# Attention with the operand loads spread over its steps, the row transfers on the SP queue, and the constants loaded before the wait for the projection's stores

### What is the reference?

```python
x = L0_attn_x                      # 2 x 2048 tokens, 256 features
xn = _layernorm(x, axis=-1)
x = x + state_space_layer(xn) + product_key_layer(xn)
xn = _layernorm(x, axis=-1)
x = x + _L1_attn_ref(xn, ...) + _L1_ffn_ref(xn, ...)

def _L1_attn_ref(x, Wq, bq, Wk, bk, Wv, bv, Wo, bo):      # 16 heads of 16
    Q, K, V = x @ Wq + bq, x @ Wk + bk, x @ Wv + bv
    Q, K = _rope_pair(Q, K)
    ...
    scores = jnp.einsum('bhqd,bhkd->bhqk', Q, K)
    scores = jnp.where(causal, -jnp.inf, scores)
    attn = jax.nn.softmax(scores / jnp.sqrt(jnp.float32(HEAD_DIM)), axis=-1)
    ctx = jnp.einsum('bhqk,bhkd->bhqd', attn, V)
    return ctx @ Wo + bo

def _L1_ffn_ref(h, ...):           # mixture of 8 experts, top 1, capacity 640
    ...
```

### What does the change do?

The three loads of constants (masks, Wo, the output bias) move from the start of attention into route, ahead of its wait for the projection's stores. The small row transfers go from GpSimd's queue to SyncE's. The 13 loads of a group, group 1 included, are issued while the group before it runs, load n when n of that group's steps are done, with the terms of Q and K in alternation. GpSimd is left with the scatters, the wait for the constants, and the additions of the bias.

```diff
...
 
         rows = ctx.enter_context(nc.sbuf_tensor("rows", [P, TILES, D], F32))
         scatter_at = ctx.enter_context(nc.sbuf_tensor("scatter_at", [P, TILES], I32))
+        wo = ctx.enter_context(nc.sbuf_tensor("wo", [P, DC, D], F32))
         with ExitStack() as c2:
             logits = c2.enter_context(nc.sbuf_tensor("logits", [P, TILES, EXPERTS], F32))
             places = Places(nc, sem, inp, c2)
             norm_project(nc, sem, inp, res, rows, ident, rowsT, v_pad, logits, places)
             operands = Operands(nc, sem, ahead, rowsT, v_pad)
-            route(nc, sem, logits, weight, gather_at, scatter_at, places, operands, identb)
+            route(nc, sem, logits, weight, gather_at, scatter_at, places, operands, identb, inp, wo)
         with ExitStack() as c3:
-            wo = c3.enter_context(nc.sbuf_tensor("wo", [P, DC, D], F32))
-            attention(nc, sem, inp, res, operands, rows, scatter_at, moe_in, wo, ident, identb)
+            attention(nc, sem, res, operands, rows, scatter_at, moe_in, ident, identb)
             ahead.close()
             ctxt = rows[:].rearrange("p t d -> p (t d)").rearrange("p (g t c) -> p g t c", g=BATCH * HG, c=HPG * HD)
             experts = Experts(nc, sem, inp, ahead, moe_in)
...
         self.k = sb("k", [P, 2, HPG, SEQ], BF16)
         self.v = sb("v", [P, 2, KT, HPG * VCOLS], F32)
         self.g_in = [sem(f"op_g_in{s}") for s in range(2)]
-        self.ones = sem("op_ones")
+        self.masks = sb("masks", [P, 2, P], F32)
+        self.bo = sb("bo", [P, D], F32)
+        self.ones, self.w_ok = sem("op_ones"), sem("op_w_ok")
         self.per_group = 16 * (2 * TERMS + 1)
 
+    def load_constants(self, sp, inp, wo):
+        for t, src in ((self.masks, inp["c_masks"]), (wo, inp["Wo"]), (self.bo, inp["bo"].broadcast_to((P, D)))):
+            sp.dma_start(t[:], src).then_inc(self.w_ok, 16)
+
+    def moves(self, g, s):
+
+        out = []
+        for n in range(TERMS):
+            for t, parts, dst in ((0, PARTS_Q, self.q), (1, PARTS_K, self.k)):
+                src = self.rowsT[t, parts[n], bass.ds(g * HPG * HD, HPG * HD), :].rearrange("(h d) s -> d h s", d=HD)
+                out.append((dst[n * HD:(n + 1) * HD, s], src))
+        out.append((self.v[:, s], self.v_pad[bass.ds(g, 1), :, :, :].rearrange("a p t c -> p (a t) c")))
+        return out
+
     def load(self, sp, g, s):
-
-        for t, parts, dst in ((0, PARTS_Q, self.q), (1, PARTS_K, self.k)):
-            for n, part in enumerate(parts):
-                src = self.rowsT[t, part, bass.ds(g * HPG * HD, HPG * HD), :].rearrange("(h d) s -> d h s", d=HD)
-                sp.dma_start(dst[n * HD:(n + 1) * HD, s], src).then_inc(self.g_in[s], 16)
-        sp.dma_start(self.v[:, s], self.v_pad[bass.ds(g, 1), :, :, :].rearrange("a p t c -> p (a t) c")).then_inc(self.g_in[s], 16)
+        for dst, src in self.moves(g, s):
+            sp.dma_start(dst, src).then_inc(self.g_in[s], 16)
 
 
 class Places:
...
             sp.dma_start(t[:], self.inp[name]).then_inc(self.ok, 16)
 
 
-def route(nc, sem, logits, weight, gather_at, scatter_at, places, operands, identb):
+def route(nc, sem, logits, weight, gather_at, scatter_at, places, operands, identb, inp, wo):
 
 
     TE = TILES * EXPERTS
...
         with nc.Block() as block:
             @block.sync
             def _(sp):
+                operands.load_constants(sp, inp, wo)
                 for stored, value in places.stores:
                     sp.wait_ge(stored, value)
                 sp.nop().then_inc(free, 1)
...
     return units
 
 
-def attention(nc, sem, inp, res, operands, rows, scatter_at, moe_in, wo, ident, identb):
+def attention(nc, sem, res, operands, rows, scatter_at, moe_in, ident, identb):
 
 
 
...
         ctxt = rows[:].rearrange("p t d -> p (t d)").rearrange("p (g t c) -> p g t c", g=G, c=HPG * HD)
         q, k, v = operands.q, operands.k, operands.v
         prob = sb("prob", [P, RING, HPG, BLK])
-        masks = sb("masks", [P, 2, P])
+        masks, bo, w_ok = operands.masks, operands.bo, operands.w_ok
         masksb = sb("masksb", [P, 2, P], BF16)
         mask_k, mask_q = masksb[:, 0, :], masksb[:, 1, :]
         peak = sb("peak", [P, HPG, SUB, QT])
...
         mrow = sb("mrow", [P, BLK], BF16)
         o = sb("o", [P, BLK])
         inv = sb("inv", [P, SUB, HPG])
-        bo = sb("bo", [P, D])
         pS = c.enter_context(nc.psum_tensor("at_pS", [P, 2, 2, BLK], F32))
         pM = c.enter_context(nc.psum_tensor("at_pM", [P, 2, BLK], F32))
         pR = c.enter_context(nc.psum_tensor("at_pR", [P, BLK], F32))
         pO = c.enter_context(nc.psum_tensor("at_pO", [P, BLK], F32))
-        names = ("w_ok", "masks_ok", "m_made", "m_left", "neg_ok", "row_made", "row_ok", "row_in",
+        names = ("masks_ok", "m_made", "m_left", "neg_ok", "row_made", "row_ok", "row_in",
                  "s_made", "p_ok", "pv", "o_ok", "turned", "inv_ok", "ctx_ok", "relay", "clean", "sent")
-        (w_ok, masks_ok, m_made, m_left, neg_ok, row_made, row_ok, row_in,
+        (masks_ok, m_made, m_left, neg_ok, row_made, row_ok, row_in,
          s_made, p_ok, pv, o_ok, turned, inv_ok, ctx_ok, relay, clean, sent) = (sem("at_" + n) for n in names)
         g_in, G_IN = operands.g_in, operands.per_group
         with nc.Block() as block:
             @block.sync
             def _(sp):
-                for t, src in ((masks, inp["c_masks"]), (wo, inp["Wo"]), (bo, inp["bo"].broadcast_to((P, D)))):
-                    sp.dma_start(t[:], src).then_inc(w_ok, 16)
-                sp.wait_ge(g_in[0], G_IN)
-                operands.load(sp, 1, 1)
-                with sp.Fori(1, ROUNDS) as rnd:
+                def place(n, it):
+                    sp.wait_ge(row_ok, n + 2)
+                    sp.nop().then_inc(relay, 1)
+                    s, qt = it // QT % 2, it % QT
+                    for h in range(HPG):
+                        sp.dma_start(q[MROW:MROW + 1, s, h, qt * BLK:(qt + 1) * BLK], mrow[32 * h:32 * h + 1, :]).then_inc(row_in, 16)
+
+                def section(rnd, s, more):
+                    if more:
+                        for n, (dst, src) in enumerate(operands.moves(rnd * 2 + s + 1, 1 - s)):
+
+                            sp.wait_ge(pv, (rnd * 2 + s) * PER + RING + n)
+                            sp.dma_start(dst, src).then_inc(g_in[1 - s], 16)
+                    for it in range(4 * s + AHEAD, 4 * s + AHEAD + (QT if more else QT - AHEAD)):
+                        place(rnd * ITEMS + it, it)
+
+                for it in range(AHEAD):
+                    place(it, it)
+                with sp.Fori(0, ROUNDS - 1) as rnd:
                     for s in range(2):
-
-                        sp.wait_ge(pv, (rnd * 2 + s - 1) * PER + RING)
-                        operands.load(sp, rnd * 2 + s, s)
+                        section(rnd, s, True)
+                section(ROUNDS - 1, 0, True)
+                section(ROUNDS - 1, 1, False)
 
             @block.gpsimd
             def _(pool):
-
-                def place(n, it):
-                    pool.wait_ge(row_ok, n + 2)
-                    pool.nop().then_inc(relay, 1)
-                    s, qt = it // QT % 2, it % QT
-                    for h in range(HPG):
-                        pool.dma_start(q[MROW:MROW + 1, s, h, qt * BLK:(qt + 1) * BLK], mrow[32 * h:32 * h + 1, :]).then_inc(row_in, 16)
-
 
                 for t in range(TILES):
                     pool.indirect_dma_start(moe_in, bass.IndirectOffsetOnAxis(ap=scatter_at[:, t:t + 1], axis=0),
                                             rows[:, t, :], None).then_inc(sent, 16)
-                for it in range(AHEAD):
-                    place(it, it)
-                with pool.Fori(0, ROUNDS - 1) as rnd:
-                    for it in range(AHEAD, AHEAD + ITEMS):
-                        place(rnd * ITEMS + it, it)
-                for it in range(AHEAD, ITEMS):
-                    place((ROUNDS - 1) * ITEMS + it, it)
                 pool.wait_ge(w_ok, 48)
                 for t in range(TILES):
                     nc.gpsimd.tensor_tensor(res[:, t, :], res[:, t, :], bo[:], ALU.add)
```

### Where does the old version spend its time?

The page is one execution under the profiler, slowest core; times in us unless marked ns, Lnnn a source line. Parts: engine busy times, 40 slices in busy tenths (PEclk is TensorE's granted clock), DMA queues, the critical chain, the costliest instruction groups (busy, mean ns, idle before and its releaser), DMA issues. The chain is left out here.

```text
span 2280.2 us, 34044 instructions
## 1 busy us (share of the span) xinstructions
PE 1976.2 (87%) x10814; PEld 1050.9 (46%) x10814; DVE 1430.8 (63%) x3991; ACT 925.3 (41%) x1172; POOL 385.5 (17%) x355
## 2 busy tenths in 40 slices
PE   4989997999977736999969999799999998999990
PEld 4445554677764421333323333233333326777770
DVE  7468884788867966777757877577777822101012
ACT  3014333423303330465636666465656682222210
POOL 4000000444443555010100000010101041000005
PEclk7999999999988965799989999899999999999995
DMA  4200000000004477005050040405040003131305
GB/s 139 93 1 0 0 0 0 1 1 1 0 5 164 126 144 168 1 2 66 2 66 2 12 56 6 62 2 66 2 66 1 1 1 116 60 118 62 120 12 159
DMA packets 60384, 108.51 MB, mean 48 GB/s; under 512 B 12240, under 2 KB 43216, under 8 KB 57424
## 3 DMA queue, kind: packets, MB, share of 16 engines
q1 hardware_dynamic: 51664, 92.93, 17.5%
q0 software_dynamic: 8576, 13.78, 2.2%
HBM read 70.62 MB, written 35.91 MB: 47 GB/s over the span
## 5 line engine op out<-in xcount | busy, mean ns | idle before, releaser
L1761 DVE TENSOR_REDUCE at_peak<-at_pM 128x1 f32<-128x512 f32 (+3 forms) x1120 | 711.8, 672 | 247.1 <-PE at_pM L1608 139.1
L1711 ACT ACTIVATE at_prob<-at_pS 128x1024 f32<-128x1024 f32 (+3 forms) x640 | 550.1, 897 | 348.1 <-PE at_pS L1634 193.7
L1608 PE MATMUL at_pM<-op_k,op_q 96*128 96x512 bf16 (+3 forms) x1280 | 432.9, 369 | 62.1 <-ACT at_masksb L1700 33.9
L1634 PE MATMUL at_pS<-op_q,op_k 97*128 97x512 bf16 (+3 forms) x1280 | 361.0, 353 | 21.6 <-issue 20.0
L1608 PEld LDWEIGHTS at_pM<-op_k,op_q 96*128 96x128 bf16 x1280 | 118.4, 99 | 447.4 <-DVE at_peak L1761 370.3
L1648 PE MATMUL at_pO<-at_prob,op_v 128*17 128x512 f32 (+3 forms) x2560 | 301.5, 538 | 7.6 <-issue 7.6
L1573 POOL DMA_DIRECT2D op_q<-at_mrow x128 | 61.2, 485 | 898.8 <-ACT at_mrow L1719 893.5
L884 POOL TENSOR_TENSOR pk_prod<-pk_a,pk_ex 128x2048 f32<-128x2048 f32 x32 | 116.4, 3636 | 487.2 <-DVE pk_a L979 473.7
L1634 PEld LDWEIGHTS at_pS<-op_q,op_k 97*128 97x128 bf16 x1280 | 116.1, 99 | 126.0 <-ACT at_prob L1711 36.6
L1974 PE MATMUL me_pO<-ex_w,me_h 128*128 128x256 f32 x640 | 139.6, 380 | 0.6 <-ACT me_h L1995 0.6
L1964 PE MATMUL me_pH<-me_xT,ex_w 128*128 128x320 f32 x512 | 139.2, 433 | 0.6 <-DVE me_xT L2012 0.6
(11 more groups left out here) (230 smaller groups left out, 2401.3 us busy)
## 6 DMA issues: line engine op xcount, KB each, us to landing
ex_w<-in_w SPq DMA_DIRECT2D x16, 1024.0 KB, 10.0
split_rows<-pj_parts SPq DMA_DIRECT2D x32, 384.0 KB, 3.3
op_q<-split_rows SPq DMA_DIRECT2D x48, 256.0 KB, 9.2
op_k<-split_rows SPq DMA_DIRECT2D x48, 256.0 KB, 19.5
moe_in<-ss_zeros SPq DMA_DIRECT2D x20, 256.0 KB, 3.1
ex_xe<-moe_in SPq DMA_DIRECT2D x8, 640.0 KB, 4.5
moe_out<-me_eo POOLq DMA_DIRECT2D x8, 640.0 KB, 10.3
v_padded<-pj_vp SPq DMA_DIRECT2D x32, 136.0 KB, 3.0
```

The lines of the kernel that those rows point to most:

```text
L1608: last = nc.tensor.matmul(bank, q[0:MROW, s, h, i * P:(i + 1) * P], k[0:MROW, s, h, ch * BLK:ch * BLK + width], start=True, stop=ch < qt)
L1634: last = nc.tensor.matmul(pS[:, pair, x, r * P:], k[0:ROWS, s, h, kt * P:(kt + 1) * P], q[0:ROWS, s, h, qt * BLK + r * P:(qt + 1) * BLK], ...
L1711: nc.scalar.activation(prob[:, step % RING, pair * 2:pair * 2 + 2, r * P:], pS[:, pair, :, r * P:], ACT.Exp, scale=HD ** -0.5).then_inc(p_ ...
L1761: nc.vector.tensor_reduce(peak[:, heads[0]:heads[0] + n, qs, ch], pM[:, bank_of(it, u), 0:n * width].rearrange("p (h k) -> p h k", h=n), A ...
```

### What were the times without the change?

| | |
|---|---|
| median of 3 runs | 2284.0 us (2283.55 to 2285.7) |
| the profiled execution, its own time | 2281.86 us |
| span of its trace | 2280.2 us |
| mean granted TensorE clock | 0.931 |
| PE busy | 1976.2 us (87%) |
| DVE busy | 1430.8 us (63%) |
| ACT busy | 925.3 us (41%) |
| POOL busy | 385.5 us (17%) |

### What was expected?

Attention was taken as bound by TensorE, with VectorE's maxima beside it. Gains of 31 us at the turns and 2 at the start, less 1 for bias additions, make 32 us: 2284.0 to 2252 us, range 2241 to 2270 (8 in 10).

### Faster or slower?

| | before | after |
|---|---|---|
| median | 2284.82 us (2283.55 to 2285.7, 4 runs) | 2248.73 us (2246.26 to 2251.61, 4 runs) |
| span of the trace | 2280.2 us | 2244.6 us |
| PE busy | 1976.2 us | 1969.8 us |
| POOL busy | 385.5 us | 324.5 us |
| mean granted clock | 0.931 | 0.938 |

A forecast was written before the change was run, and what follows sets the result against it.

The forecast's parts named there:

- What costs is that the burst and the turn meet: Attention's loop turns: groups 2 and 4 lose 21.1 and 19.6 us; where 13 loads meet straight code, TensorE stays busy.
- What waits is the fetch of instructions: At the loop's turn: the jump's instruction fetch queues behind 13 transfers issued at once; spread, behind one or two.
- The clock at half beside the empty engine: Where the loop turns back: TensorE busy 2.98 us of 10, DMA engines full, its clock at half.
- 31 us back at the turns: Spreading the loads over 13 steps regains 31 of 40.7 us, leaving some 5 us at each of two turns.
- 2 us at the start: Start of attention: constants sent first end TensorE's 5.0 us wait for masks, partly only moved; 2 us gained.
- 1 us lost to the bias additions beside the maxima: Start of attention: GpSimd's bias additions, moved there beside VectorE's maxima, may cost 1 us.
- The row transfers off the path: Attention's row transfers were not on the path, as GpSimd idled until each row was made; no gain counted.
- The way to slower that was named: Spread loads still cost the turn's whole loss; rows wait in SyncE's queue, 1 us per group: 2290 us; slower: 0.03.

### Why was the prediction right, and which of its terms were off?

The forecast was 2252 us (2241 to 2270) and the median came out at 2248.73 us. The main cause is that before, 13 operand loads, issued at once at a group's start, were in flight when TensorE's loop turned back for its next instructions. The first item behind each of the two turns took 31.15 and 27.63 us before and 17.75 and 17.65 us after. That is 23.4 of the 35.6 us between the spans. That the sum came so close is in part luck: it had 7.6 us too much for these two items, and against that 2.8 us too little for the start of attention, a loss of 1 us that did not occur, and no term for 7.4 us that turned up elsewhere, 2.8 of them in stretches that vary as much from trace to trace.

- **What costs is that the burst and the turn meet: right.** With the loads issued at once and the row transfers on GpSimd as before (only the constants early, group 1's loads later and the order of Q and K changed) the kernel took 2281.76 us, the time of the kernel before. With one wait changed in that form, so that the loads are spread, it took 2252.8 us. With the loads at once but five steps later, and the row transfers on SyncE's queue, it took 2254.91 us.
- **What waits is the fetch of instructions: borne out by the traces, though no run changed the fetch alone.** Before, TensorE stood 10.8 and 4.5 us at the first turn with no semaphore to wait for, the second time between two matmuls that have no wait between them. The profile's DMA view counts packets of instructions apart, on two queues. All 28 such holes over 0.3 us in attention, in eight traces, end 1.5 to 2.1 us after a packet of one of them, q8, has ended. At a turn with the burst ahead of it that packet started 5.7 to 7.4 us into the first hole, and without a burst ahead 0.0 to 1.0 us into it. That q8 brings TensorE's instructions is read from this fit. The Trainium skill, page "Runtime: NRT & Kernel Launch", section "Instruction fetch mechanics", says that a taken branch whose target isn't already held makes a fetch by DMA that the engine has to wait for. The traces agree: with no load in flight TensorE still stood 3.5 and 2.6 us at the two turns, and where the loop is left, with a burst in flight, it had no such hole.
- **The clock at half beside the empty engine: rightly read, and it follows the holes.** Behind each hole at the first turn, before and after, the granted clock was 0.52 to 0.56 over stretches of 4 to 5 us, and about 2.7 of the 13.4 us saved at the first turn are work that ran longer beside the holes.
- **31 us back at the turns: too much.** It was 23.4 us, with 2.6 us in the items right behind. The figure had been sized as the whole difference between groups less what spread loads would still cost. The loss had been taken as what groups 2 and 4 had over group 3, 40.7 us, and about 5 us a turn was left for spread loads that keep the engines busy. That reason was wrong. With no load in flight the items at the turns still took 17.2 and 17.6 us, so the 6 us over the 11.30 us of straight code are the turn's own: 3.5 and 2.6 us of hole, and the rest work at the lower clock (granted 0.80 and 0.71 over the item, 1.00 in straight code). Also, the first item of an even group takes longer than that of an odd one even where the loop is left, 11.30 against 9.63 us, mostly because TensorE waits there 0.70 us for VectorE and 0.81 us for ScalarE before it goes on; no spreading could win that.
- **2 us at the start: too little.** The reason for the 2 us was that part of the 5.0 us would only be moved. Nearly all of the wait for the constants went, 4.8 us; putting the constants back made the stretch 5.4 us longer than in the changed kernel. They go out between 829.5 and 830.8 us, ahead of the first operand load at 831.52 us, and TensorE starts 32.4 us behind that load, where before the loads were in 31.5 us behind the first. So some 0.9 us were moved.
- **1 us lost to the bias additions beside the maxima: it wasn't there.** GpSimd's additions ran from 888.5 to 910.3 us beside the maxima, and the first three row copies stand 20.78 and 31.93 us apart both before and after.
- **The row transfers off the path: right, but their place on SyncE's queue isn't idle.** With the loads spread and the rows back on GpSimd's queue, attention took 914.1 us from first to last output copy, against 913.8 us. But with all loads again issued at once and nothing else undone, the kernel took only 2255.28 us, because SyncE stood at the group's last row and so began the burst 5.1 us behind the group's boundary (the copy of its last item's output), as TensorE came over the turn. With that row sent behind the burst it took 2296.12 us. So the change holds two remedies for one loss, and either alone gives most of it: against 2281.76 us, the rows on SyncE's queue alone give 26 us and the spreading alone 29 us.
- **The way to slower that was named**, rows held up in SyncE's queue behind loads, did not occur in the changed kernel, and its second items of groups 1, 3 and 5 took 22.3 us. It is real in the order with the last row behind the burst: there TensorE got the row 26 us after its issue, and three items lost some 3.8 us each.

Bursts away from a turn have a small cost of the same kind. With the burst five steps later, one item of group 0 took 39.93 in place of 36.49 us, behind a hole of 1.94 us; with the burst alone put back, one item of group 1 took 39.36 in place of 36.49 us, behind a hole of 1.44 us. Both ended 1.6 to 1.8 us after a packet of q8, and TensorE then ran 3 to 4 us at the lower clock (granted 0.50). Left open is why the packet comes late at one such place and in time at most others.

### What carries over to other kernels?

Look at what is in flight when an engine's loop turns back. If a hole ends by "issue" while the DMA engines are full, look for a packet of an instruction queue that ends just ahead of it, and start the large transfers some microseconds behind the turn or spread them. Here a start 5.1 us behind the group's boundary was worth 26 us (2255.28 against 2281.76 us with neither) and the spreading 29 us (2252.8 us), which took one wait value. When one engine issues both, small urgent transfers belong ahead of the bulk: the other order cost 11.4 us here. A comparison of stretches should set like against like, such as the same item in straight code, before the difference is called a loss.

### What did the runs show of the hardware?

- A turn of the loop cost TensorE some 6 us over straight code even with no load in flight (17.2 and 17.6 us against 11.30 us), and 16 to 21 us with a burst ahead of it (27.63 to 32.09 us).
- A packet of the instruction queue q8 waits its turn among the data: at a turn it started 5.7 to 7.4 us into TensorE's first hole with a burst ahead of it, and at most 1.0 us into it without. TensorE resumed 1.5 to 2.1 us after its end in all 28 holes.
- Where the loop is left, a burst at full engines did not slow attention: the first item of group 6 took 11.30 us with a burst in flight and 11.30 us with spread loads (12.89 us in one trace, with spread loads and the constants late). Elsewhere a burst cost 0.3 to 0.7 us in the second items of groups 1, 3 and 5 of the kernel before, and up to 3.4 us where TensorE stopped by "issue" (39.93 against 36.49 us).
- Most items of attention repeat to 0.02 us between kernels, so the marks of single items resolve terms of under 1 us where medians do not. The items at the turns don't: with the loads spread they took 16.80 to 18.21 us.
